# New orders of the same steps on five queues of a one-core attention and quantised feed-forward block

## Chip, core and metric

The kernel runs on one core of a Trainium2 chip. The metric is the device time of one execution in microseconds, the median of several runs; profiles and traces come from one further execution of the same program.

## What is computed

The reference is a "sandwich" block over x of shape 1 x 1024 x 512: an attention layer and a feed-forward layer, each between two layer norms and with a residual. Weights are wq (512 x 4096), wk and wv (512 x 1024), wo (4096 x 512), a feed-forward weight (512 x 512) and its bias. Everything is float32. Cut to what matters:

```python
def attn(x):                                  # 32 heads of 128, 8 KV heads, 4 query heads to each
    q, k, v = rope(x @ wq), rope(x @ wk), x @ wv
    p = softmax(mask(q @ k.T / sqrt(128)))    # causal
    return (p @ v).reshape(1, 1024, 4096) @ wo

def ffn(x):                                   # both operands rounded to the FP4 grid first
    return fp4_per_token(clip(x, -3, 3)) @ fp4_per_group(weight).T + bias

x = x + layernorm(attn(layernorm(x)))
x = x + layernorm(ffn(layernorm(x)))
```

## The kernel before

Each float32 operand of a matmul is split into a high half, rounded to the fp32r type, and a low half, the rest. A product is then three matmuls: high x high, high x low and low x high. ScalarE makes the high halves (casts), VectorE or GpSimd the low ones (subtractions).

The loop runs over the 8 groups of one KV head with its 4 query heads, and it is software-pipelined: a part `first` projects group 0, a `body` runs seven times (it finishes group g and starts group g+1), and a part `last` finishes group 7 and runs the feed-forward layer. The 1024 positions are 8 tiles of 128 queries (t = 0 to 7). What each engine does, and in which order, is written out by hand: ORDERS (line 78) holds one list for each queue and part, each entry a letter and a number, and a function `run` on each engine walks the list. An entry with a ' belongs to the next group. All engines run their lists strictly in order and meet in semaphores only, so an entry that waits holds all behind it on its queue. The same letter on several engines is the same piece of work at its successive stages:

- **P0 to P5**, projections: P0, P1 (queries) and P2 (key and value) for the first half of the positions, P3 to P5 for the second. TensorE (L580, 24 matmuls), VectorE the products of the rotation (L986, L989, L990), GpSimd their sum (L859). **C0 to C5**: ScalarE casts the rotated queries or keys (L741), VectorE subtracts (L1001). **U, V**: the values are transposed (TensorE L588) and split (ScalarE L733, VectorE L996).
- **S0 to S23**, score units: two heads at once in tiles 0 to 3 (S0 to S7), one head in tiles 4 to 7 (S8 to S23). TensorE (L603 to L605), VectorE the masked row maximum (L1012), ScalarE the exponential (L756). **D0 to D23**: VectorE turns the probabilities in 32 x 32 blocks (L1017), SP moves them with four copies to pT (L475). Three buffers `prob` make an exponential wait until the copies of three units before have landed.
- **E0 to E35**, blocks of pT (t, j), numbered along the tiles, so tile 1 begins with E1, tile 2 with E3, then 6, 10, 15, 21, 28: ScalarE the high half (L766), GpSimd the low one (L864). **O0 to O35** on TensorE are the three matmuls of each block with the values (L617 to L619). They add up in `ps_o`, which has one bank, so the first block of a tile waits until VectorE has scaled the tile before (`o_scaled`).
- **R, I, J, O0 to O7** for tile t: VectorE takes reciprocals of the row sums (R, L1023), SP saves them to DRAM (I, L481) and loads them back spread over all partitions (J, L487), VectorE multiplies the tile with them (O, L1033), ScalarE and GpSimd split the result (O, L772 and L869). J of tile t waits for the landing of I and for the scaling of tile t-1, since `inv_b` has one buffer. **W0 to W7**: TensorE multiplies with wo (L632), VectorE adds to y_acc (L1039).
- **K, L**: SP loads pieces of wq, wk, wv (K) and wo (L) for the next group into two staging buffers, ScalarE and GpSimd split them (L710, L848; L718, L852). ScalarE's L0 of the next group waits for W7.
- Feed-forward, in `last`: Z, Y, X quantise, transpose and split the weight; a, c, e are statistics of layer norms, b, d, f what follows them, d also the rounding to the grid (11 VectorE instructions); G and H transpose and multiply the tokens; s stores. The late load (SP `l`) fetches x again and the bias.

PSUM has three slots of two banks that P, S, N, X, G and H take in turn, in TensorE's order: each waits until the use three before it has been read (for S by the exponential, for P0, P1, P3, P4 by the rotation, for P2, P5 by V). Three lines of `values`, `load_inverse` and `place_turned` carry the waits that the prediction follows:

```python
            pe.wait_ge(o_scaled, upto(TILES, G, t - OUT_BANKS + 1))         # values, j == 0
            sp.wait_ge(o_scaled, upto(TILES, G, t - INV_BUFS + 1))          # load_inverse
            act.wait_ge(turned_placed[u % PROB_BUFS], SAVED * upto(TURNS, G, u // PROB_BUFS))   # exponentials
```

Of the kernel before, what the change touches and what calls it, by code (L numbers as in the profile page):

```python
# [76 lines left out]

ORDERS = {
    ("TensorE", "first"): """
        N0' N1' N2' N3' N4' N5' P0' N6' P1' N7' P2' U0' P3' S0' P4' S1' S2' S3' S4' S5' P5' S6' U1' S7' O0'  # L80
# [18 lines left out]
        E4 E5 S8 S9 O1 O2 S10 E6 E7 E8 E9 S11 S12 X0 S13 b0 S14 E10 E11 O3 S15 S16 S17 E12 E13 E14 X1 S18
        E15 S19 E16 O4 b1 E17 E18 S20 S21 E19 E20 S22 E21 b2 E22 b3 X2 d0 E23 E24 E25 S23 d1 E26 O5 E27 E28  # L100
        E29 E30 X3 b4 d2 G0 E31 O6 G1 E32 d3 E33 E34 b5 E35 d4 b6 O7 d5 G2 f0 G3 b7 f1 G4 f2 d6 G5 d7 f3 f4
        G6 G7 f5 f6 f7""",
# [36 lines left out]

# [1059 lines left out]
```

## Time and profile before

| | us |
|---|---|
| median of 3 runs | 1094.75 |
| lowest, highest | 1093.15, 1094.89 |
| the profiled execution, its own time | 1095.76 |
| its span, first to last instruction | 1094.0 |

In the profile PE is TensorE's matmuls and PEld its weight loads, DVE is VectorE, ACT ScalarE, POOL GpSimd, SPq the queue of DMA issues. Times are microseconds from the start of the span. A timeline row gives start, length, engine, line, operation, what is written <- read, shapes, the number of instructions merged, and in square brackets the idle time before it and what ended that. Matmuls overlap in the array, so a matmul's length is more than its distance to the next one. PEclk is the granted share of TensorE's full clock.

### The profile page before, as it was taken

To read this page: it belongs to the slowest core of one execution; us is meant where nothing else is said; L and a number is where in the kernel's file an instruction comes from. 1 tells how busy PE (TensorE), PEld (TensorE's weight loads), DVE (VectorE), ACT (ScalarE), POOL (GpSimd) and SP (SyncE) were. 2 spreads that over 40 slices of the span, in tenths; PEclk is the share of its full clock that TensorE was granted. 3 is DMA by queue.
4 is the path that set the end of the run, shared out by engine and by line. 5 is a ranking of instruction groups with operands and counts; after the bars stand their busy time and mean duration, and the time that the engine had idled before them with its cause. 6 is when DMAs were issued, how large, how long until landed. Compare 5 with 4: busy or idle time off the path is not lost.

```text
span 1094.0 us, 16508 instructions
## 1 busy us (share of the span) xinstructions
PE 946.9 (87%) x4272; PEld 767.7 (70%) x4272; DVE 827.4 (76%) x1343; ACT 528.9 (48%) x1053; POOL 727.3 (66%) x574
## 2 busy tenths in 40 slices
...
GB/s 197 20 58 171 160 106 32 153 146 131 70 93 175 147 101 43 155 166 130 31 126 172 140 75 76 159 174 99 38 158 154 128 55 106 210 92 97 59 10 67
DMA packets 152521, 122.51 MB, mean 112 GB/s; under 512 B 33584, under 2 KB 132144, under 8 KB 152496
## 3 DMA queue, kind: packets, MB, share of 16 engines
...
q14 instruction: 15, 0.12, 0.0%
...
## 4 chain that ended last, share of the span: by engine, by line
issue 26%; POOL 25%; DVE 14%; PE 14%; SPq 9%; DMA 6%; ACT 3%; POOLq 1%; DVEq 0%; ACTq 0%
POOL pT L864 13%; SPq L475 8%; PE ps_s L580 7%; POOL rope_a L859 4%; POOL oT_lo L869 3%; DMA inv_b<-inverses 3%; DMA pT<-prob 3%; POOL wqkv_lo L848 2%; DVE prob L1017 2%; DVE ps_s L1012 2%; DVE rounded L1057 2%; PE ps_r L632 2%; ACT prob L756 2%; PE ps_o L617 1%; PE ps_o L619 1%
## 5 line engine op out<-in xcount | busy, mean ns | idle before, releaser
L864 POOL TENSOR_TENSOR pT<-pT,pT_hi 128x512 fp32r<-128x512 f32 x288 | 381.7, 1341 | 219.3 <-ACT pT_hi L766 219.2
L756 ACT ACTIVATE prob<-ps_s,neg_max 128x128 f32<-128x128 f32 (+7 forms) x256 | 188.6, 739 | 160.8 <-DMA pT<-prob 85.4
L766 ACT CAST pT_hi<-pT 128x512 fp32r<-128x512 f32 x288 | 168.4, 617 | 166.3 <-PE ps_o L619 130.4
L1017 DVE STREAM_TRANSPOSE prob<-prob 128x768 f32<-128x768 f32 (+4 forms) x192 | 184.8, 969 | 72.0 <-ACT prob L756 70.3
L1012 DVE CUSTOM_DVE_ANT_0 ps_s<-ps_s,mask_b 128x128 f32<-128x128 f32 (+7 forms) x256 | 189.2, 770 | 30.2 <-PE ps_s L605 29.0
L617 PE MATMUL ps_o<-pT_hi,v_hi 128*128 128x512 f32 x288 | 126.2, 438 | 75.6 <-DVE o_sb L1033 60.6
L603 PE MATMUL ps_s<-kT_hi,qT_hi 128*128 128x512 f32 (+3 forms) x384 | 138.8, 361 | 18.0 <-DVE rope_b L990 8.1
L604 PE MATMUL ps_s<-kT_lo,qT_hi 128*128 128x512 f32 (+3 forms) x384 | 136.1, 354 | 0.0
L605 PE MATMUL ps_s<-kT_hi,qT_lo 128*128 128x512 f32 (+3 forms) x384 | 135.4, 353 | 0.0
L859 POOL TENSOR_TENSOR rope_a<-rope_a,rope_b 128x1024 f32<-128x1024 f32 (+1 forms) x48 | 106.6, 2221 | 41.3 <-DVE rope_b L990 41.3
L617 PEld LDWEIGHTS ps_o<-pT_hi,v_hi 128*128 128x128 f32 x288 | 57.6, 200 | 97.8 <-issue 39.9
L580 PE MATMUL ps_s<-xT_hi,wqkv_hi 128*128 128x512 f32 x384 | 122.4, 400 | 0.7 <-DVE xT_lo L964 0.7
L580 PE MATMUL ps_s<-xT_hi,wqkv_lo 128*128 128x512 f32 x384 | 121.6, 398 | 0.0
L580 PE MATMUL ps_s<-xT_lo,wqkv_hi 128*128 128x512 f32 x384 | 121.6, 398 | 0.0
L619 PE MATMUL ps_o<-pT,v_hi 128*128 128x512 f32 x288 | 120.9, 420 | 0.0
L1033 DVE TENSOR_TENSOR o_sb<-ps_o,inv_b 128x512 f32<-128x512 f32 x64 | 67.7, 1058 | 69.9 <-DMA inv_b<-inverses 69.8
L618 PE MATMUL ps_o<-pT_hi,v_lo 128*128 128x512 f32 x288 | 119.7, 416 | 0.0
L869 POOL TENSOR_TENSOR oT_lo<-o_sb,oT_hi 128x512 fp32r<-128x512 f32 x64 | 83.3, 1301 | 53.4 <-ACT oT_hi L772 53.2
L632 PE MATMUL ps_r<-wo_hi,oT_hi 128*128 128x512 f32 x256 | 101.8, 397 | 6.1 <-POOL oT_lo L869 3.9
L603 PEld LDWEIGHTS ps_s<-kT_hi,qT_hi 128*128 128x128 f32 x384 | 76.7, 200 | 38.5 <-DVE rope_b L990 11.6
L632 PE MATMUL ps_r<-wo_lo,oT_hi 128*128 128x512 f32 x256 | 100.7, 393 | 0.0
L632 PE MATMUL ps_r<-wo_hi,oT_lo 128*128 128x512 f32 x256 | 100.4, 392 | 0.0
...
## 6 DMA issues: line engine op xcount, KB each, us to landing
pT<-prob SPq DMA_DIRECT2D x192, 128.0 KB, 2.7
pT<-prob SPq DMA_DIRECT2D x192, 96.0 KB, 2.4
...
pT<-prob SPq DMA_DIRECT2D x128, 112.0 KB, 2.5
pT<-prob SPq DMA_DIRECT2D x128, 80.0 KB, 2.2
...
stage<-in_L_attn_wo_dram SPq DMA_DIRECT2D x64, 128.0 KB, 2.8
...
```

Of the source, the lines that this page charges most:

```text
L580: last = nc.tensor.matmul(ps_s[:, s, i * BANK:(i + 1) * BANK], b[:, kt, head * P:(head + 1) * P], a[:, kt, columns], start=m == 0, stop=m ...
L603: nc.tensor.matmul(to, qT_hi[:, h, q_rows], kT_hi[:, c0:c1], start=True, stop=False)
L604: nc.tensor.matmul(to, qT_hi[:, h, q_rows], kT_lo[:, c0:c1], start=False, stop=False)
L605: last = nc.tensor.matmul(to, qT_lo[:, h, q_rows], kT_hi[:, c0:c1], start=False, stop=True)
L617: nc.tensor.matmul(to, v_hi[:, j, :], hi, start=j == 0, stop=False)
L632: last = nc.tensor.matmul(ps_r[:, s, :], a[:, head], b[:, h, :], start=n == 1, stop=n == 3 * REP)
L756: nc.scalar.activation(to[:, i], src, ACT.Exp, bias=neg_max[:, c:c + 1], scale=-1.0, accum_out=row_sum[:, c:c + 1]).then_inc(exp_done, 1)
L766: nc.scalar.copy(by_quad(pT_hi[:, b % HI_BUFS, :]), pT_block(b).bitcast(F32)).then_inc(pT_hi_done, 1)
L859: nc.gpsimd.tensor_tensor(a, a, rope_b[:, 0:width], ALU.add).then_inc(rope_sum, 1)
L864: nc.gpsimd.tensor_tensor(block, block.bitcast(F32), by_quad(pT_hi[:, b % HI_BUFS, :]).bitcast(F32), ALU.subtract).then_inc(pT_lo_done, 1)
L1012: nc.vector.tensor_tensor_reduce(scores, scores, mask_b[:, SEQ - width:SEQ], -1.0, 3.0e38, ALU.add, ALU.min, neg_max[:, c:c + 1]).then_inc ...
L1017: nc.vector.transpose(prob_unit(u), prob_unit(u)).then_inc(prob_turned, 1)
```

## The change

Only ORDERS changes: the lists of all five queues and all three parts are permuted (a few entries move between a body and the part or turn before it: E4 and E5 on ScalarE, E3 on GpSimd, S8 and R3 on VectorE, D7 on SP). No entry is added or dropped, no function is touched, and the semaphore conditions stay the same, except that PSUM slots follow TensorE's new order. The lists of the body and three of the other parts' lists:

```diff
     ("TensorE", "first"): """
-        N0' N1' N2' N3' N4' N5' P0' N6' P1' N7' P2' U0' P3' S0' P4' S1' S2' S3' S4' S5' P5' S6' U1' S7' O0'
+        N0' N1' N2' N3' N4' N5' P0' N6' P1' N7' P2' P3' S0' U0' S1' S2' S3' S4' P4' S5' S6' S7' O0' P5' U1'
         O1' O2' S8' S9' S10'""",
     ("TensorE", "body"): """
-        W0 O3 O4 O5 S11 W1 S12 O6 S13 O7 O8 W2 O9 S14 S15 S16 O10 O11 S17 W3 O12 S18 O13 O14 S19 P0' S20 O15
-        O16 S21 O17 S22 O18 O19 O20 S23 P1' O21 O22 W4 O23 O24 P2' O25 O26 O27 P3' O28 S0' O29 U0' O30 O31
-        W5 P4' S1' O32 O33 S2' W6 S3' O34 O35 S4' S5' P5' W7 S6' U1' O0' S7' O1' O2' S8' S9' S10'""",
+        O3 O4 O5 W0 S11 S12 S13 W1 O6 S14 S15 S16 O7 O8 O9 W2 O10 O11 S17 W3 O12 O13 O14 S18 S19 P0' S20 O15
+        O16 O17 W4 S21 O18 S22 O19 O20 S23 O21 P1' O22 O23 O24 P2' O25 O26 O27 P3' O28 O29 O30 W5 O31 U0'
+        O32 O33 S0' S1' S2' W6 S3' S4' O34 O35 P4' W7 S5' S6' S7' P5' O0' O1' U1' O2' S8' S9' S10'""",
...
     ("ScalarE", "body"): """
-        E4 E5 S8 S9 O1 E6 S10 E7 E8 K0' O2 S11 E9 K1' S12 S13 E10 E11 O3 S14 E12 E13 E14 S15 K2' K3' S16 S17
-        S18 E15 E16 S19 E17 E18 O4 E19 E20 S20 S21 E21 E22 E23 S22 E24 E25 E26 C0' E27 S23 O5 C1' C2' E28
-        E29 E30 U0' E31 V0' E32 E33 O6 C3' E34 S0' E35 S1' S2' S3' O7 E0' S4' S5' C4' E1' E2' U1' L0' L1'
-        C5' V1' S6' O0' L2' S7' L3' E3'""",
+        S8 K0' S9 S10 E6 O1 K1' E7 E8 S11 S12 O2 E9 S13 S14 E10 E11 E12 O3 E13 K2' K3' E14 S15 S16 S17 E15
+        E16 E17 S18 S19 O4 E18 E19 E20 S20 S21 E21 E22 O5 E23 E24 S22 S23 E25 E26 C0' E27 E28 U0' E29 E30
+        C1' C2' E31 E32 E33 E34 V0' O6 E35 S0' S1' S2' S3' C3' S4' O7 E0' L0' L1' E1' S5' S6' L2' S7' E2'
+        L3' U1' C4' O0' C5' E3' V1' E4' E5'""",
...
     ("VectorE", "body"): """
-        S8 R3 O1 S9 S10 W0 D8 D9 D10 O2 S11 W1 D11 S12 S13 D12 W2 R4 O3 S14 D13 S15 D14 D15 S16 S17 D16 W3
-        S18 D17 D18 S19 O4 R5 R6 D19 P0' S20 S21 S22 S23 D20 O5 P1' D21 D22 D23 C0' P2' W4 C1' C2' R7 O6 P3'
-        V0' W5 S0' C3' D0' S1' P4' S2' D1' S3' D2' W6 O7 D3' S4' S5' R0' R1' D4' D5' P5' R2' C4' S6' V1' O0'
-        S7' C5' D6' W7 D7'""",
+        O1 S9 S10 D8 D9 D10 W0 S11 S12 D11 O2 R4 S13 S14 D12 D13 W1 O3 S15 W2 D14 S16 S17 R5 D15 D16 S18 S19
+        W3 D17 O4 D18 D19 R6 P0' S20 S21 D20 O5 S22 S23 D21 D22 D23 R7 C0' P1' P2' W4 O6 C1' C2' P3' V0' W5
+        S0' S1' D0' D1' R0' W6 S2' S3' S4' R1' D2' O7 D3' D4' C3' P4' S5' W7 S6' S7' D5' D6' D7' R2' R3' P5'
+        O0' C4' C5' V1' S8'""",
     ("VectorE", "last"): """
-        S8 S9 O1 R3 D8 S10 W0 D9 Z0 O2 Y0 S11 D10 S12 S13 W1 D11 a0 S14 O3 R4 X0 D12 D13 W2 c0 a1 S15 S16
-        D14 S17 Y1 S18 R5 D15 D16 Y2 D17 O4 D18 X1 S19 W3 S20 D19 a2 a3 S21 c1 D20 S22 S23 D21 Y3 W4 O5 d0
-        D22 D23 c2 c3 R6 R7 X2 a4 d1 X3 W5 O6 d2 c4 a5 d3 W6 a6 c5 e0 O7 d4 c6 W7 a7 e1 e2 d5 c7 e3 d6 e4 d7
-        e5 e6 e7""",
+        O1 S9 S10 D8 D9 W0 Z0 S11 S12 S13 O2 D10 W1 a0 a1 D11 R4 Y0 D12 W2 D13 O3 S14 S15 S16 D14 Y1 R5 X0
+        D15 W3 S17 S18 S19 D16 a2 S20 a3 O4 D17 D18 c0 c1 S21 D19 R6 Y2 D20 D21 S22 S23 W4 X1 O5 D22 Y3 D23
+        d0 c2 c3 a4 O6 W5 d1 X2 X3 c4 a5 R7 d2 W6 a6 c5 e0 d3 c6 O7 e1 d4 W7 a7 e2 d5 e3 c7 d6 e4 d7 e5 e6
+        e7""",
...
     ("GpSimd", "body"): """
-        E3 E4 E5 O1 E6 E7 E8 O2 K0' E9 K1' E10 E11 O3 E12 E13 E14 K2' K3' E15 E16 E17 E18 E19 E20 O4 E21 E22
-        E23 P0' E24 E25 E26 P1' O5 E27 P2' E28 E29 E30 E31 E32 P3' E33 E34 O6 E35 P4' O7 E0' E1' P5' L0' L1'
-        E2' O0' L2' L3'""",
+        E4 E5 K0' O1 K1' E6 E7 E8 E9 O2 E10 E11 E12 O3 E13 E14 K2' K3' E15 E16 E17 O4 E18 P0' E19 E20 E21
+        E22 E23 E24 O5 E25 E26 E27 P1' E28 E29 P2' E30 E31 E32 E33 O6 E34 E35 P3' O7 E0' L0' L1' P4' L2' E1'
+        E2' L3' P5' O0' E3'""",
...
     ("DMA", "body"): """
-        D7 J2 K0' K1' D8 D9 I3 D10 D11 J3 K2' D12 K3' D13 D14 D15 I4 D16 J4 D17 D18 D19 L0' L1' I5 J5 I6 J6
-        D20 D21 D22 D23 I7 J7 D0' D1' D2' D3' I0' D4' D5' J0' I1' L2' I2' L3' J1' D6'""",
+        K0' I3 J2 K1' D8 D9 D10 D11 I4 J3 K2' K3' D12 D13 D14 D15 J4 D16 I5 D17 J5 D18 D19 D20 D21 D22 L0'
+        I6 I7 D23 J6 L1' J7 D0' D1' I0' D2' D3' D4' J0' L2' L3' I1' D5' I2' D6' J1' D7'""",
     ("DMA", "last"): """
-        w0 D7 I3 J2 l0 D8 D9 J3 D10 D11 I4 D12 J4 D13 D14 D15 I5 D16 D17 D18 J5 D19 D20 D21 D22 D23 I6 I7 J6
-        J7 s0 s1 s2 s3 s4 s5 s6 s7""",
+        w0 J2 l0 D8 D9 D10 I3 I4 D11 J3 J4 D12 D13 D14 D15 D16 D17 D18 I5 I6 D19 J5 D20 J6 D21 D22 D23 I7 J7
+        s0 s1 s2 s3 s4 s5 s6 s7""",
```

## Rows read from the trace of the kernel before

**Rows 1.** The page, part 1: busy time of each engine.

```profile
PE 946.9 (87%) x4272; PEld 767.7 (70%) x4272; DVE 827.4 (76%) x1343; ACT 528.9 (48%) x1053; POOL 727.3 (66%) x574
```

**Rows 2.** Windows: length, then busy PE, PEld, DVE, ACT, POOL; PEclk, DMA.

```profile
451.00:570.00 119.00, 110.17 (x502) 90.09 (x500) 87.13 (x138) 62.36 (x126) 83.44 (x59) 0.99 0.48 118
...
928.00:1088.00 160.00, 107.04 (x523) 81.98 (x521) 147.90 (x272) 61.97 (x106) 98.94 (x125) 0.87 0.32 91
```

**Rows 3.** The chain that ended last, in order of time: P3, four turns apart.

```profile
401.03 5.60 PE ps_s L580 x24
...
879.97 5.59 PE ps_s L580 x24
```

**Rows 4.** The waits of PE: total us, times, longest.

```profile
PE ps_o L617 <- DVE o_sb L1033: 60.6, 17, 6.1
PE ps_o L617 <- POOL pT L864: 15.0, 13, 3.6
```

**Rows 5.** Timeline of PE: the end of S16 and the start of O10.

```profile
470.32 0.34 PE L605 MATMUL ps_s<-kT_hi,qT_lo 128*128 128x384 f32 x1
474.01 0.79 PE L617 MATMUL ps_o<-pT_hi,v_hi 128*128 128x512 f32 x1 [3.35 <-DVE o_sb L1033]
```

**Rows 6.** Windows: the 3 us behind that wait (PEclk is third from the end).

```profile
474.00:477.00 3.00, 2.99 (x7) 2.42 (x8) 3.00 (x6) 2.54 (x6) 1.96 (x2) 0.50 0.70 195
```

**Rows 7.** Timeline of SP ahead of O10: I3, D10 and D11, J3.

```profile
463.16 0.36 SPq L481 DMA_DIRECT2D inverses<-row_inv  x1
463.63 5.10 SPq L475 DMA_DIRECT2D pT<-prob  x8
468.93 0.44 SPq L487 DMA_DIRECT2D inv_b<-inverses  x1
```

**Rows 8.** Timeline of DVE: the scaling of tile 3.

```profile
472.72 1.07 DVE L1033 TENSOR_TENSOR o_sb<-ps_o,inv_b 128x512 f32<-128x512 f32 x1 [5.07 <-DMA inv_b<-inverses]
```

**Rows 9.** Timeline of PE: the starts of O1 and S8 of the next group.

```profile
563.91 0.49 PE L617 MATMUL ps_o<-pT_hi,v_hi 128*128 128x512 f32 x1 [2.98 <-DVE o_sb L1033]
...
566.45 0.44 PE L603 MATMUL ps_s<-kT_hi,qT_hi 128*128 128x384 f32 x1 [0.89 <-DVE kT_lo L1001]
```

**Rows 10.** Timelines of DVE and ACT: steps of P3, D5, P5, C4, S6, O0, S7, W7, D7.

```profile
526.79 1.23 DVE L986 TENSOR_TENSOR rope_a<-ps_s,cos_t 128x1024 f32<-128x1024 f32 x1 [1.48 <-PE ps_s L580]
...
553.47 0.98 DVE L1017 STREAM_TRANSPOSE prob<-prob 128x768 f32<-128x768 f32 x1 [1.13 <-ACT prob L756]
554.38 0.68 DVE L986 TENSOR_TENSOR rope_a<-ps_s,cos_t 128x512 f32<-128x512 f32 x1
...
556.58 1.29 DVE L1001 TENSOR_TENSOR qT_lo<-rope_a,qT_hi 128x1024 fp32r<-128x1024 f32 x1
...
560.06 0.69 ACT L756 ACTIVATE prob<-ps_s,neg_max 128x512 f32<-128x512 f32 x1
...
562.73 1.05 DVE L1033 TENSOR_TENSOR o_sb<-ps_o,inv_b 128x512 f32<-128x512 f32 x1 [1.84 <-DMA inv_b<-inverses]
...
564.31 0.73 DVE L1012 CUSTOM_DVE_ANT_0 ps_s<-ps_s,mask_b 128x512 f32<-128x512 f32 x1
...
567.48 0.65 DVE L1039 TENSOR_TENSOR y_acc<-ps_r,y_acc 128x512 f32<-128x512 f32 x1
568.05 1.22 DVE L1017 STREAM_TRANSPOSE prob<-prob 128x1024 f32<-128x1024 f32 x1
```

**Rows 11.** The page, part 6: the copies of D, us from issue to landing last.

```profile
pT<-prob SPq DMA_DIRECT2D x192, 128.0 KB, 2.7
```

**Rows 12.** Timelines of POOL and DVE: E27, C0; E0; P5's sum.

```profile
517.85 2.29 POOL L864 TENSOR_TENSOR pT<-pT,pT_hi 128x512 fp32r<-128x512 f32 x1
...
516.66 2.33 DVE L1001 TENSOR_TENSOR qT_lo<-rope_a,qT_hi 128x1024 fp32r<-128x1024 f32 x1
...
550.46 1.30 POOL L864 TENSOR_TENSOR pT<-pT,pT_hi 128x512 fp32r<-128x512 f32 x1
...
556.75 2.27 POOL L859 TENSOR_TENSOR rope_a<-rope_a,rope_b 128x512 f32<-128x512 f32 x1
```

More of the change, by code:

```diff
@@ L85 @@
-        W5 P4' S1' O32 O33 S2' W6 S3' O34 O35 S4' S5' P5' W7 S6' U1' O0' S7' O1' O2' S8' S9' S10'""",
+        O3 O4 O5 W0 S11 S12 S13 W1 O6 S14 S15 S16 O7 O8 O9 W2 O10 O11 S17 W3 O12 O13 O14 S18 S19 P0' S20 O15
+        O16 O17 W4 S21 O18 S22 O19 O20 S23 O21 P1' O22 O23 O24 P2' O25 O26 O27 P3' O28 O29 O30 W5 O31 U0'
+        O32 O33 S0' S1' S2' W6 S3' S4' O34 O35 P4' W7 S5' S6' S7' P5' O0' O1' U1' O2' S8' S9' S10'""",
     ("TensorE", "last"): """
-        W0 S11 O3 S12 O4 O5 W1 O6 S13 O7 O8 S14 O9 X0 W2 S15 S16 S17 O10 S18 S19 W3 X1 O11 O12 O13 O14 O15
@@ L88 @@
-        S20 S21 S22 S23 X2 O16 O17 O18 W4 O19 O20 O21 O22 O23 O24 O25 G0 X3 W5 O26 O27 G1 O28 O29 H0 G2 O30
-        O31 W6 O32 G3 O33 O34 O35 H1 W7 H2 G4 H3 H4 G5 G6 H5 H6 G7 H7""",
+        W0 O3 O4 O5 S11 S12 S13 W1 W2 O6 S14 S15 S16 O7 O8 O9 X0 O10 W3 O11 S17 S18 S19 S20 O12 O13 O14 S21
+        O15 X1 W4 S22 S23 O16 O17 O18 O19 O20 X2 O21 O22 O23 O24 O25 O26 W5 G0 O27 X3 O28 O29 O30 G1 H0 W6
+        G2 H1 O31 O32 O33 O34 O35 H2 G3 W7 G4 H3 H4 G5 G6 H5 H6 G7 H7""",
     ("ScalarE", "first"): """
-        K0' K1' N0' K2' N1' N2' K3' N3' L0' N4' N5' N6' N7' C0' L1' U0' C1' V0' C2' S0' C3' S1' S2' S3' L2'
@@ L92 @@
-        C4' L3' S4' E0' S5' U1' E1' E2' V1' C5' S6' O0' S7' E3'""",
+        K0' K1' N0' K2' N1' N2' K3' N3' N4' N5' N6' N7' L0' C0' U0' C1' C2' L1' V0' L2' L3' S0' S1' S2' C3'
+        S3' E0' S4' S5' S6' E1' E2' C4' S7' U1' V1' O0' C5' E3' E4' E5'""",
     ("ScalarE", "body"): """
-        E4 E5 S8 S9 O1 E6 S10 E7 E8 K0' O2 S11 E9 K1' S12 S13 E10 E11 O3 S14 E12 E13 E14 S15 K2' K3' S16 S17
-        S18 E15 E16 S19 E17 E18 O4 E19 E20 S20 S21 E21 E22 E23 S22 E24 E25 E26 C0' E27 S23 O5 C1' C2' E28
@@ L98 @@
     ("ScalarE", "last"): """
[L99 to L102, printed above, removed]
+        S8 S9 S10 E6 E7 E8 O1 O2 S11 S12 S13 E9 E10 O3 S14 S15 X0 E11 S16 b0 E12 E13 S17 E14 E15 b1 E16 S18
+        E17 S19 E18 O4 b2 b3 X1 S20 S21 E19 E20 E21 E22 E23 S22 E24 O5 E25 S23 E26 d0 E27 E28 X2 E29 E30 d1
@@ L103 @@
+        b4 X3 O6 G0 E31 E32 d2 E33 b5 d3 G1 G2 E34 E35 b6 O7 d4 f0 f1 d5 G3 G4 f2 b7 d6 d7 G5 f3 f4 G6 G7 f5
+        f6 f7""",
     ("VectorE", "first"): """
-        A0' A1' A2' A3' B0' B1' B2' A4' A5' B3' B4' B5' N0' N1' N2' N3' A6' A7' B6' B7' N4' I0' N5' P0' N6'
-        P1' C0' N7' P2' C1' C2' V0' P3' S0' D0' P4' S1' S2' S3' D1' C3' D2' R0' S4' D3' C4' S5' R1' D4' P5'
-        D5' S6' R2' S7' O0' V1' C5' D6' D7'""",
+        A0' A1' B0' A2' B1' B2' A3' A4' A5' B3' B4' N0' B5' N1' N2' N3' N4' A6' A7' I0' B6' B7' N5' P0' N6'
@@ L107 @@
+        P1' N7' C0' P2' C1' C2' P3' V0' S0' S1' S2' D0' D1' D2' S3' S4' C3' R0' D3' R1' P4' S5' S6' D4' D5'
+        O0' S7' D6' R2' P5' D7' C4' C5' V1' R3' S8'""",
     ("VectorE", "body"): """
-        S8 R3 O1 S9 S10 W0 D8 D9 D10 O2 S11 W1 D11 S12 S13 D12 W2 R4 O3 S14 D13 S15 D14 D15 S16 S17 D16 W3
-        S18 D17 D18 S19 O4 R5 R6 D19 P0' S20 S21 S22 S23 D20 O5 P1' D21 D22 D23 C0' P2' W4 C1' C2' R7 O6 P3'
-        V0' W5 S0' C3' D0' S1' P4' S2' D1' S3' D2' W6 O7 D3' S4' S5' R0' R1' D4' D5' P5' R2' C4' S6' V1' O0'
@@ L117 @@
+        e7""",
     ("GpSimd", "first"): """
-        A0' A1' K0' A2' K1' A3' A4' A5' K2' K3' A6' A7' L0' M0' P0' P1' L1' P2' P3' P4' E0' E1' P5' E2' L2'
-        O0' L3'""",
+        A0' A1' K0' A2' K1' A3' A4' A5' K2' K3' A6' A7' P0' L0' P1' P2' L1' M0' P3' E0' P4' L2' L3' E1' P5'
+        E2' O0' E3'""",
     ("GpSimd", "body"): """
-        E3 E4 E5 O1 E6 E7 E8 O2 K0' E9 K1' E10 E11 O3 E12 E13 E14 K2' K3' E15 E16 E17 E18 E19 E20 O4 E21 E22
-        E23 P0' E24 E25 E26 P1' O5 E27 P2' E28 E29 E30 E31 E32 P3' E33 E34 O6 E35 P4' O7 E0' E1' P5' L0' L1'
```

10 lines of the change are left out of this document (5 added, 5 removed).

## The prediction

> **What bounds it now.** I read the busy shares first: TensorE is busy 87% of the span, no other engine above 76% [rows 1]. The windows by stage then split the run: one turn of the loop has TensorE busy 110.2 of 119 us, while from the start of the last part (928 us) VectorE is busy 147.9 of 160 us and TensorE only 107.0 [rows 2]. So there are two bounds, TensorE in the loop and VectorE behind it. The chain of work gives the period of a turn: P3 starts at 401.03 and, four turns later, at 879.97 us, so 119.7 us [rows 3]. About 9.4 us of that is TensorE idle, and only this can be won in the loop. The waits name its causes: for VectorE's scaling of a finished tile (o_sb) 60.6 us, for the low halves of the probabilities 15.0 [rows 4], all others less.
>
> The timeline shows the largest wait. O10, the first block of tile 4, needs the only bank of ps_o back from the scaling of tile 3 (VectorE's O3). TensorE stands from 470.66 to 474.01, 3.35 us, and behind that the granted clock is 0.50, the 1.2 GHz level [rows 5, 6]: seven matmuls fill the 3 us in which 13 fit at 0.23, another 1.5 us. Why O3 was late is on SP's queue: I3 went out at 463.16, then the eight copies of D10 and D11, then J3 at 468.93 [rows 7]; VectorE sat idle for 5.07 us until J3 had landed, at 472.7, with S14 and D13 stuck behind O3 [rows 8]. The second wait is O1, 2.98 us, for O0's scaling, then 0.89 us at S8 for kT_lo [rows 9]. W0 (0.65), S22 (0.72) and O27 (0.27) make up the rest.
>
> **The change, part by part.** Nothing is added or removed; each moved step keeps its instructions, DMAs and waits. A TensorE step is priced by P3, 24 matmuls in 5.60 us, 0.23 each [rows 3]: O 0.7, W 2.8, P 5.6, scores in proportion to their columns.
>
> *I3 and J3 (SP).* I3 moves ahead of J2, K1 and D8 to D11. J3 stays behind D11 and gets I4 in front of it. Before O10 the body holds the same TensorE work in both orders: W0 to W2 8.3, O3 to O9 4.8, S11 to S16 6.3, 19.4 us. SP's new list up to J3 is K0 1.4, I3 0.4, J2 0.4, K1 1.4, D8 to D11 4 x 2.55 (eight copies took 5.10 [rows 7]), I4 0.4: 14.2 us. With the landing (3.8 from issue to VectorE's start [rows 7, 8]) and the scaling 1.1 that is 19.3 us after SP enters the body. SP enters when D7 is out, and D7 waits for J1, and that for O0's scaling: about 3 us after it. TensorE enters after O1, U1, O2, S8 to S10 and their stalls, 4.5 to 6 us after it. So the scaling is ready some 1.5 to 2.5 us before TensorE asks, and W2, now between O9 and O10, covers the part of it that needs O9 itself. Gain 3.4 us and the 1.5 us of slow clock: **-4.9**. If J3 is 4 us late the gain is only about 1; bounds -4.9 and -1.
>
> *P5, O0, O1 (VectorE, TensorE).* S6, S7 and W7 go ahead of P5, so behind P5 TensorE has only O0 (0.7) before O1 needs O0's scaling. VectorE has to run P5's three products (0.68 to 0.69 each, 2.1) and O0 (1.05) [rows 10] with 0.5 of hand-over: a stall of 2.9 us where 2.98 stood. **0**. The bound below is zero stall (-3), if O0 could pass P5; its place in the queue excludes that. The bound above is P5 starting late: VectorE now has S5, W7, S6, S7, D5, D6, D7, R2, R3 ahead of it. From the end of P4's matmuls these and P4 take 3.7 + 1.1 + 0.65 + 1.35 + 1.35 + 0.98 + 1.23 + 1.22 + 0.3 = 11.9 us (P4 three products of 1.23, S6 and S7 two heads of 0.7, W7, D5 and D7 as shown [rows 10]); TensorE needs W7, S5, S6, S7, P5, 12.2 us. That is no slack. D7 also needs S7's two exponentials (0.69 each [rows 10]), and ScalarE has L2, with its load, in front of those. I take 0, bound +2.
>
> *C5 and S8.* From the end of P5 on VectorE: GpSimd's sum, ScalarE's cast 0.6, C4 1.29, C5. The sum took 2.27 us here [rows 12]. TensorE has O1, U1, O2 to cover. I get 1 to 2 us of waiting for 0.89: **+0.6**.
>
> *W4, P4 and other TensorE moves.* S22 now has W4 and O17 more between itself and P0, so its 0.72 goes; W0 moves behind O3 to O5, which wait on O1's scaling instead, J1 landing about when S10 ends: 0.1 worse. O27 keeps half. O6 and O21 come up to 0.4 and 0.2 us before their scalings are done. Together **-0.3**.
>
> *K0 on ScalarE* now stands before S9, S10 and E6, and its load is issued last of the old body. S9 then waits some 2 us for it. S12 needs S9's bank about 3.5 us later, so that slack hides it; without it every microsecond counts.
>
> One turn: -4.9 + 0 + 0.6 - 0.3 = -4.6 us, seven turns **-32**.
>
> *First part.* P4 goes behind S1 to S4 and P5 behind O0: O1's stall is covered by P5, but S1 now waits for V0, which stands behind P3's rotation on VectorE (3.7 us), and S8 for C5. I take 0, bounds -4 and +4.
>
> *Last part.* Nearly all of it is VectorE's own work, which no order removes; it is idle 12.1 of 160 us [rows 2]. The new order brings S11 to S13 and O2 before Y0 and fills the wait for the late load. I take **-3**, bounds -8 and +6, the latter because durations depend on the neighbour.
>
> That dependence shows in the rows: GpSimd's E takes 1.30 us alone and 2.29 us when VectorE's C0 runs, and C0 then takes 2.33 us [rows 12]. The Trainium skill, "SBUF — State Buffer", section "Who interferes with whom", says that the two share a port pair, taken whole for an instruction, and that the second one blocks fully. The two rows agree with it: both steps are a microsecond longer. By this rule an order made with fixed durations is late wherever it brings two such steps together, which speaks against this change; the time that would give is the first rival's.
>
> **The sum** against the profiled execution's own 1095.76 us (span 1094.0 and 1.76 around it; 1.0 above the median 1094.75): 1095.8 - 32 - 3 = **1061 us**. The bounds of the parts give it a range of its own of 1046 to 1076.
>
> **Rivals.** *Collisions eat half.* The order puts C4, C5, V1 of VectorE beside P5, O0, E3 of GpSimd, at the place without slack. Each of two more collisions costs about 1 us by the difference 2.29 - 1.30 [rows 12]; a late J3 does the same. A turn then wins 2.3 us, no gain behind the loop: 1095.8 - 16 = 1080. For it: the loop's casts already collide. Against: as many collisions are in the period of before.
>
> *A new wait in VectorE's queue (slower).* D7 stands before P5, so a late exponential of S7 holds P5, and through it O0, O1, C5, S8, J1, D7's copies and K0 behind them. S7's exponential waits for ScalarE's L2, L2 for its load, that load for GpSimd's L0 and, on SP, for J0 in front of it. A load of inverses took 3.8 us to arrive [rows 7, 8], the copies of D take 2.7 [rows 11], so one slip passes on. It decides from 4.6 us late in each turn; at 6.5 us it costs 1.9 a turn, 13 in all, 1109 us. Against: L2's load has some 1 us of slack, and the slip would have to be five times that.
>
> *TensorE nearly without idle time.* If O0's inverse is there early and the clock never falls, a turn wins 8 of the 9.4 us: 1037. Against: P5 and O0 follow each other on VectorE.
>
> *No effect.* Another step of the single ps_o bank (O6, O15, O21) becomes late by what O10 wins: 1095.
>
> **Chances.** My forecast 0.55, collisions 0.20, slower 0.12, nearly no idle time 0.10, no effect 0.03. A measurement here can tell about 0.2% (2 us) from no change. Faster by more: 0.55 + 0.10 + 0.19 = 0.84; within: 0.04; slower: 0.12. The range 1034 to 1094 takes in the forecast, the collisions and the best case, and leaves out the slower one and the fringe.
>
> **What would show it.** Right: P3's starts 115 us apart; no idle time ahead of O10 and none of the slow matmuls behind it; J3 landing before O9 ends; O1 still waiting some 3 us for o_sb, right behind P5; VectorE idle less than 12 us in the last part. Wrong: P5's products on VectorE starting more than 1 us behind P5's last matmul, an O10 that still waits, S12 waiting for ScalarE behind K0, or a period over 118 us.

## The result and the profile after

| | before | after |
|---|---|---|
| median of the runs, us | 1094.82 | 1045.45 |
| lowest, highest | 1093.15, 1099.11 | 1044.95, 1047.2 |
| span of the profiled execution | 1094.0 | 1045.4 |

The ratio is 0.955 (95% interval 0.952 to 0.958): 49 us less, where 35 were forecast. The busy times of the page answer [rows 1]:

```profile
PE 938.4 (90%) x4272; PEld 761.7 (73%) x4272; DVE 840.8 (80%) x1343; ACT 528.4 (51%) x1053; POOL 734.7 (70%) x574
```

The same instructions, and yet TensorE is busy 8.5 us less, VectorE 13.4 more and GpSimd 7.4 more. The first is the clock: 15.6 us less in the loop, but 7.5 more behind it, where the granted clock fell from 0.87 to 0.82. In the other two the same steps last longer beside each other: of the 15 us that VectorE gains in the loop 13.3 are in its subtractions (L1001), C2 above all (0.68 us before, 1.76 after) and C3 (1.23 and 2.03), while products, row maxima and scalings last as before. The windows show a turn and the last part, as [rows 2] did:

```profile
451.00:564.00 113.00, 108.67 (x502) 88.98 (x501) 89.98 (x139) 62.15 (x127) 84.31 (x59) 1.00 0.49 125
881.00:1040.00 159.00, 113.01 (x520) 85.58 (x518) 147.36 (x270) 60.91 (x104) 95.75 (x123) 0.83 0.30 84
```

A turn lasts 113.0 us with 4.3 of TensorE idle, where it was 119 with 8.8. The last part is as long as it was, although TensorE is slower in it. P3 stands four turns apart in the chain of before [rows 3]; in the chain of after P5 does, at

```profile
413.64 5.84 PE ps_s L580 x24
...
866.40 5.84 PE ps_s L580 x24
```

that is 113.2 us a turn. To divide the run alike in both kernels I cut it at TensorE's end of S10, ahead of which the same work is done in either order: first part 87.1 before and 89.0 after, seven turns 843.4 and 792.9, last part 163.5 and 163.5. So **all of the gain is in the loop**, 50.5 us or 7.2 a turn. The first part's 2 us come and go: kernels below with the same first part had 86.7 to 89.8. The windows over the seven turns, of before and of after:

```profile
87.00:930.40 843.40, 781.37 (x3502) 638.72 (x3501) 614.85 (x968) 436.15 (x884) 583.21 (x407) 0.97 0.48 118
```
```profile
89.00:881.90 792.90, 765.75 (x3502) 627.88 (x3502) 629.90 (x967) 434.99 (x882) 590.51 (x407) 0.99 0.49 125
```

TensorE's idle time falls from 62.0 to 27.1 us, 5.0 a turn, and its busy time by 15.6, 2.2 a turn, with the mean granted clock up from 0.97 to 0.99. PE's waits in those turns of after account for nearly all of the idle time that is left:

```profile
PE ps_o L617 <- DVE o_sb L1033: 20.9, 13, 2.7
PE ps_o L617 <- POOL pT L864: 3.3, 8, 0.4
PE ps_s L603 <- DVE kT_lo L1001: 2.9, 4, 0.9
```

The 20.9 are O1's 2.66 in each of seven turns and some 0.4 at O3; nothing is left of O10. Of the 3.3 for GpSimd 0.4 a turn stand at O30, whose low half E30 now runs beside VectorE's C1 and C2 and takes 2.15 us instead of 1.3. In PE's timeline O9, W2 and O10 now follow without a gap ([rows 5] had 3.35 us there); shown are the end of O9, W2's first and last matmul and O10's first:

```profile
558.60 0.40 PE L619 MATMUL ps_o<-pT,v_hi 128*128 128x512 f32 x1
558.84 0.39 PE L632 MATMUL ps_r<-wo_hi,oT_hi 128*128 128x512 f32 x1
...
561.36 0.39 PE L632 MATMUL ps_r<-wo_hi,oT_lo 128*128 128x512 f32 x1
561.58 0.39 PE L617 MATMUL ps_o<-pT_hi,v_hi 128*128 128x512 f32 x1
```

SP's J3 of the same turn and VectorE's O3, which answer to [rows 7, 8]:

```profile
555.72 0.33 SPq L487 DMA_DIRECT2D inv_b<-inverses  x1
```
```profile
559.54 1.07 DVE L1033 TENSOR_TENSOR o_sb<-ps_o,inv_b 128x512 f32<-128x512 f32 x1 [1.41 <-DMA inv_b<-inverses]
```

J3 went out 3.8 us before the scaling began; it landed a little after O9's end, not before it. The scaling ends at 560.61 under W2, 1.0 us before TensorE asks for the bank.

Where did J3's lead come from? It stands behind D11 on SP in the old list as in the new one. Measured from the end of TensorE's S10, J3 goes out 18.6 us later before and 14.0 after (mean of seven), and J2 already 3.7 and 0.3. So 3.4 of the 4.6 us are won ahead of J2, at the end of the turn before: there the old list has J1, then a wait for D6, D6 and D7, then J2, and the new one has D6 done ahead of J1. Shown are J1, the D copies behind it and J2, of before (S10 ends at 451.14) and of after (541.67):

```profile
444.98 0.51 SPq L487 DMA_DIRECT2D inv_b<-inverses  x1
448.13 5.58 SPq L475 DMA_DIRECT2D pT<-prob  x8
454.04 0.33 SPq L487 DMA_DIRECT2D inv_b<-inverses  x1
```
```profile
535.69 0.33 SPq L487 DMA_DIRECT2D inv_b<-inverses  x1
536.14 2.49 SPq L475 DMA_DIRECT2D pT<-prob  x4
...
541.97 0.33 SPq L487 DMA_DIRECT2D inv_b<-inverses  x1
```

Then the end of the turn on PE and on VectorE ([rows 9, 10] for before): O1 and S8; P5's first product, O0, C4, C5.

```profile
535.80 0.49 PE L617 MATMUL ps_o<-pT_hi,v_hi 128*128 128x512 f32 x1 [2.66 <-DVE o_sb L1033]
...
538.76 0.44 PE L603 MATMUL ps_s<-kT_hi,qT_hi 128*128 128x384 f32 x1 [0.86 <-DVE kT_lo L1001]
```
```profile
532.47 0.69 DVE L986 TENSOR_TENSOR rope_a<-ps_s,cos_t 128x512 f32<-128x512 f32 x1 [0.47 <-PE ps_s L580]
...
534.60 1.07 DVE L1033 TENSOR_TENSOR o_sb<-ps_o,inv_b 128x512 f32<-128x512 f32 x1
535.58 1.42 DVE L1001 TENSOR_TENSOR qT_lo<-rope_a,qT_hi 128x1024 fp32r<-128x1024 f32 x1
536.93 1.77 DVE L1001 TENSOR_TENSOR kT_lo<-rope_a,kT_hi 128x512 fp32r<-128x512 f32 x1
```

VectorE waited 0.47 us for P5, so nine entries ahead of it made nothing late; in the seven turns that slack is 0.5 to 0.6 us. O0's scaling follows the products at once. Before, it waited 1.7 to 2.7 us in each turn for its inverse, as in [rows 10].

### The profile page after: what moved, and what is told of

It reads as the page before. It is cut to its first block, busy times and chain, and to the rows that moved or that the text cites. A ratio compares the mean times of both kernels' runs of the same rounds, so it can differ in the third digit from the quotient of the medians.

```text
span 1045.4 us, 16505 instructions
## 1 busy us (share of the span) xinstructions
PE 938.4 (90%) x4272; PEld 761.7 (73%) x4272; DVE 840.8 (80%) x1343; ACT 528.4 (51%) x1053; POOL 734.7 (70%) x574
## 4 chain that ended last, share of the span: by engine, by line
PE 35%; POOL 25%; issue 20%; DVE 15%; SPq 2%; DMA 2%; ACT 1%; POOLq 1%; DVEq 0%; ACTq 0%
POOL pT L864 15%; PE ps_s L580 11%; PE ps_r L632 9%; POOL oT_lo L869 3%; PE ps_s L603 3%; PE ps_s L604 3%; POOL wqkv_lo L848 3%; PE ps_s L605 3%; POOL rope_a L859 2%; PE ps_o L617 2%; PE ps_o L619 2%; PE ps_o L618 2%; DVE rounded L1057 2%; DVE prob L1017 2%; SPq L475 1%
## 5 line engine op out<-in xcount | busy, mean ns | idle before, releaser
L864 POOL TENSOR_TENSOR pT<-pT,pT_hi 128x512 fp32r<-128x512 f32 x288 | 396.1, 1399 | 113.9 <-ACT pT_hi L766 113.8
L766 ACT CAST pT_hi<-pT 128x512 fp32r<-128x512 f32 x288 | 173.4, 619 | 148.0 <-PE ps_o L619 84.5
L617 PE MATMUL ps_o<-pT_hi,v_hi 128*128 128x512 f32 x288 | 122.6, 426 | 34.4 <-DVE o_sb L1033 21.3
L869 POOL TENSOR_TENSOR oT_lo<-o_sb,oT_hi 128x512 fp32r<-128x512 f32 x64 | 86.3, 1349 | 86.9 <-ACT oT_hi L772 86.9
L603 PE MATMUL ps_s<-kT_hi,qT_hi 128*128 128x512 f32 (+3 forms) x384 | 134.3, 350 | 11.5 <-DVE kT_lo L1001 4.7
L604 PE MATMUL ps_s<-kT_lo,qT_hi 128*128 128x512 f32 (+3 forms) x384 | 133.1, 347 | 0.0
L859 POOL TENSOR_TENSOR rope_a<-rope_a,rope_b 128x1024 f32<-128x1024 f32 (+1 forms) x48 | 98.5, 2051 | 37.9 <-DVE rope_b L990 37.8
L619 PE MATMUL ps_o<-pT,v_hi 128*128 128x512 f32 x288 | 117.8, 409 | 0.0
L618 PE MATMUL ps_o<-pT_hi,v_lo 128*128 128x512 f32 x288 | 116.7, 405 | 0.0
L580 PEld LDWEIGHTS ps_s<-xT_hi,wqkv_hi 128*128 128x128 f32 x384 | 71.6, 189 | 19.1 <-ACT prob L756 3.3
```

The source lines that it names most:

```text
L580: last = nc.tensor.matmul(ps_s[:, s, i * BANK:(i + 1) * BANK], b[:, kt, head * P:(head + 1) * P], a[:, kt, columns], start=m == 0, stop=m ...
L603: nc.tensor.matmul(to, qT_hi[:, h, q_rows], kT_hi[:, c0:c1], start=True, stop=False)
L604: nc.tensor.matmul(to, qT_hi[:, h, q_rows], kT_lo[:, c0:c1], start=False, stop=False)
L617: nc.tensor.matmul(to, v_hi[:, j, :], hi, start=j == 0, stop=False)
L619: nc.tensor.matmul(to, v_hi[:, j, :], lo, start=False, stop=j == t).then_inc(pv_done, 1)
L766: nc.scalar.copy(by_quad(pT_hi[:, b % HI_BUFS, :]), pT_block(b).bitcast(F32)).then_inc(pT_hi_done, 1)
```

## The experiments

Each is the kernel after with the edit shown, except one. A turn is compared with the 113.3 us of after (792.9 / 7). Ratios are to the kernel before on the same chip, where it took 1096 to 1102 us; they compare better than the times do.

### Where the inverse comes from: SP's order and W2

**J3 behind K2 and K3** (SP, body):

```diff
-... I4 J3 K2' K3' D12 ...
+... I4 K2' K3' J3 D12 ...
```

> SP's list of the body alone: J3 goes behind K2 and K3, 2.9 us later, and nothing else in a turn does. In the changed kernel O3's scaling ends 1.0 us before TensorE asks for O10 (560.6 against 561.6). Theory A (J3's landing is what O10 would wait for): O10 waits 1.8 to 2.0 us a turn, with the clock behind it 2 to 3, so 14 to 21 us more than 1045: 1059 to 1066. Theory B (as the run with D6 behind J1 suggests, a later SP shows elsewhere first, at W1 and O6, and O10 has more slack than that): under 1052.

Measured 1076.2 us, ratio 0.980 [0.977, 0.983]; O10 waits in every turn, 2.2 to 3.5 us, mean 2.9, and a turn is 3.9 longer. O10 in the fourth turn:

```profile
464.94 0.49 PE L617 MATMUL ps_o<-pT_hi,v_hi 128*128 128x512 f32 x1 [2.16 <-DVE o_sb L1033]
```

J3 goes out 3.2 us later and lands 3.8 later (mean), and most of the old wait is back: the time at which J3 goes out decides O10's wait. The slack that after has there is what TensorE's asking leaves behind the end of the scaling, 0.6 to 1.4 us. The wait is longer than forecast because the landing is later by more than the issue. The rest of the 3.9 us is a slower clock, and mostly not behind O10, where it stays full in four turns, but behind O1, where it is 0.50 to 0.79.

**W2 back ahead of O9** (TensorE, body):

```diff
-... O7 O8 O9 W2 O10 ...
+... O7 O8 W2 O9 O10 ...
```

> TensorE's list of the body alone: W2 goes back between O8 and O9, so O10 follows O9 directly. Theory A (O3's scaling, 1.07 us plus hand-over behind O9's end, is hidden by W2): O9 ends at about 561.8, O3 at 563.0, O10 waits 1.4 to 1.6 us a turn, too short for the clock to matter much: 1055 to 1058 against 1045.5. Theory B (only J3's landing sets O10, and that is unchanged): 1045 to 1047.

1059.8 us, ratio 0.967 [0.964, 0.970]. O10 waits 1.33 or 1.34 us in each turn, right behind the scaling that can't start before O9:

```profile
456.89 0.49 PE L617 MATMUL ps_o<-pT_hi,v_hi 128*128 128x512 f32 x1 [1.33 <-DVE o_sb L1033]
```

A turn is 1.9 longer. So W2's place is the other part of the gain at O10: with the inverse early, the scaling itself still has to be covered. Behind these waits the clock stays full in all seven turns.

**I3 back behind D9** (SP, body):

```diff
-K0' I3 J2 K1' D8 D9 D10 ...
+K0' J2 K1' D8 D9 I3 D10 ...
```

> SP's list of the body alone: I3 goes back behind D9, to its old place, 2 us of landing ahead of J3's turn. Theory A (J3 goes out when D11 and I4 are out, whenever I3 was): no change, 1045 to 1047. Theory B (the early I3 is what makes J3 early, as the prediction's list of moves has it): J3 later, O10 waits again, 1052 or more.

1052.0 us, ratio 0.960 [0.957, 0.962], spans 1048.0 against 1045.4; a turn is 0.4 longer, and O10 does not wait. J3 goes out 0.7 us later, which the slack takes up. The early I3, the first move that the prediction names, does little by itself.

**The old kernel with J3 early** (before, SP's body):

```diff
-... I3 D10 D11 J3 K2' ...
+... I3 J3 D10 D11 K2' ...
```

> The kernel before with one swap in SP's body: J3 right behind I3, ahead of D10 and D11. Theory A (two chains end at O10: J3 to the scaling, and D11 to the block's halves, so one swap only moves the delay to the other): J3 lands 3.3 us earlier, D10 and D11 go out 2.5 us later, E10 is ready at about 474.5 where O10 started at 474.0; no gain, 1090 to 1100. Theory B (J3's place on SP's queue is the whole cause of the wait): 3.4 us and the slow clock's 1.5 a turn won, 1060 to 1072.

1107.5 us, ratio 1.009 [1.007, 1.011]: 0.9% slower. O10 waits 1.3 to 2.2 us instead of 3.2 to 3.7, and no longer for the scaling but for GpSimd's low half of its block, as theory A said; and S16 now waits 0.4 to 2.9 us for ScalarE, whose exponential stands behind the later D10 and D11. One swap in the old order moves the delay to a second chain; an early J3 is not enough there.

**D6 behind J1** (SP, body):

```diff
-... D5' I2' D6' J1' D7'
+... D5' I2' J1' D6' D7'
```

> SP's list of the body alone: D6 goes behind J1 (I2 J1 D6 D7 instead of I2 D6 J1 D7). J1 keeps its time, since it waits for O0's scaling anyway, and SP enters the next turn one group of four copies, 2.5 us, later. Theory A (the new order wins because SP is ahead of TensorE at the head of a turn, so that J3 lands before TensorE asks for O10): J3 lands at about 561.7 instead of 559.2, O3 ends at about 563.1, TensorE is through with W2 at 561.6, so O10 waits 1.6 to 1.8 us and the clock may fall behind it (another 0 to 1.5): 11 to 23 us more than the changed kernel's 1045.5, so 1057 to 1068. Theory B (TensorE's own new order makes the gain, SP has slack): 1045 to 1048.

1057.2 us, ratio 0.965 [0.963, 0.968], a turn 1.1 longer. The time is what theory A gave, by another way: O10 does not wait (0.06 us once). J3 goes out only 1.3 us later in the mean, not 2.5, so this move alone is a part of the 4.6 us. K0's load lands later, and ScalarE stands in front of S9:

```profile
548.25 0.88 ACT L710 CAST wqkv_hi<-stage 128x768 fp32r<-128x768 f32 x1 [3.35 <-DMA stage<-in_L_attn_wv_dram]
549.03 0.80 ACT L756 ACTIVATE prob<-ps_s,neg_max 128x640 f32<-128x640 f32 x1
```

O1 on ScalarE and GpSimd follows later, and TensorE waits a little at W1 (0.2 to 0.4) and O6 (0.1 to 0.5). O9 ends about a microsecond later too, so the later J3 does not reach O10. That the time fitted theory A was a coincidence. The run does not refute that SP's lead brings J3 in time; it takes away too little of the lead to test that.

### Behind P5: who holds O1 and S8

**GpSimd's O0 behind E3** (body):

```diff
-... L3' P5' O0' E3'
+... L3' P5' E3' O0'
```

> The changed kernel with one swap on GpSimd: the low half of O0 behind that of E3, so that it no longer runs beside VectorE's C5, which takes 1.77 us there and about 0.7 where GpSimd is idle. Theory A (the two block each other): C5 falls to 0.7 to 0.9, S8's wait of 0.86 us goes to 0.1 or less, O3's stays, 0.5 to 0.8 us a turn, 1040 to 1043. Theory B (C5's length is its own and S8 waits for ScalarE's cast): S8's wait stays, 1045 to 1047.

C5 takes 0.69 us instead of 1.77, and S8 waits in no turn:

```profile
533.97 1.43 DVE L1001 TENSOR_TENSOR qT_lo<-rope_a,qT_hi 128x1024 fp32r<-128x1024 f32 x1
535.32 0.69 DVE L1001 TENSOR_TENSOR kT_lo<-rope_a,kT_hi 128x512 fp32r<-128x512 f32 x1
```

But the time is 1049.2 us, ratio 0.955 [0.954, 0.957], and the seven turns are 792.1 against 792.9: nothing won. The turns show why. The third and the fifth, where the clock behind O1 stays full, take 111.9 us, 1.1 to 1.2 less than in after. In the fourth and the sixth O3 waits 0.8 at their start instead of 0.4, O1, U1 and O2 run at the 1.2 GHz level behind O1's wait, and the turns take 113.6 and 115.0 against 113.0 and 113.8. The collision is shown; what avoiding it wins in two turns is lost in the turns behind them, to O3's wait and the slower clock. The Trainium skill, "SBUF — State Buffer", section "Who interferes with whom", says that a VectorE instruction with two inputs in SBUF contends with a GpSimd instruction that reads SBUF, and that the order of issue decides which of the two blocks. The order of after agrees: GpSimd's O0, issued at 536.46 while C4 ran to 537.00, took 1.70 instead of 1.30, and C5 ended 0.54 after O0:

```profile
536.46 1.70 POOL L869 TENSOR_TENSOR oT_lo<-o_sb,oT_hi 128x512 fp32r<-128x512 f32 x1 [0.54 <-ACT oT_hi L772]
```

**O0 ahead of P5** (TensorE and VectorE, body):

```diff
 TensorE
-... S7' P5' O0' O1' ...
+... S7' O0' P5' O1' ...
 VectorE
-... R3' P5' O0' C4' ...
+... R3' O0' P5' C4' ...
```

> The changed kernel with O0 ahead of P5 on TensorE and on VectorE, so that O1's 2.66 us of waiting is covered by P5. Theory A (C5, behind P5 on VectorE, GpSimd and ScalarE, then ends the stall: it needs 5 us from P5's end, TensorE has O1, U1, O2 to fill 1.8): O1's wait goes, S8's grows from 0.86 to about 2.6, O3's goes, some 1 us a turn, 1036 to 1041. Theory B (the whole wait is won): 2.7 us a turn, 1025 to 1030.

1061.1 us, ratio 0.966 [0.965, 0.968], a turn 1.7 longer. O1's wait goes, as theory A said (at most 0.46 stays), but S8 waits 4.0 to 4.2 instead of 2.6:

```profile
543.98 0.69 PE L603 MATMUL ps_s<-kT_hi,qT_hi 128*128 128x384 f32 x1 [4.04 <-DVE kT_lo L1001]
```
```profile
539.85 2.30 POOL L859 TENSOR_TENSOR rope_a<-rope_a,rope_b 128x512 f32<-128x512 f32 x1 [0.73 <-DVE rope_b L990]
```

GpSimd's sum of P5 now meets C4 and takes 2.30, not 1.27, and ScalarE's cast and C5 follow it. So the chain behind P5 was longer than the stall at O1, and here one long stall is worse than the two short ones.

**C4 ahead of P5 as well** (VectorE and ScalarE, with O0 ahead of P5 on TensorE):

```diff
 VectorE
-... D5' D6' D7' R2' R3' P5' O0' C4' C5' V1' S8'
+... D5' D6' R2' R3' O0' C4' P5' C5' D7' V1' S8'
 ScalarE
-... S7' E2' L3' U1' C4' O0' C5' ...
+... S7' E2' L3' C4' O0' U1' C5' ...
```

> The order with O0 ahead of P5 took O1's wait away and put 4.1 us at S8, as C4 ran beside GpSimd's sum of P5 (2.30) and C5 was late. Here O0 is ahead of P5 on TensorE, and VectorE has D5, D6, R2, R3, O0, C4, P5, C5, D7: C4 runs while TensorE makes P5, D7 behind C5; ScalarE has C4 and O0 ahead of U1. Theory A (the place behind P5 is a chain P5, sum, cast, C5 that TensorE must wait for, and the collision made it longer): the sum takes 1.27 again, O1 waits under 0.3, S8 waits 2.8 to 3.3 us instead of 2.66 + 0.86 = 3.5; the turn is 0 to 0.7 shorter, 1041 to 1046 us. Rival B (VectorE is full between P4 and P5, so C4 and O0 make P5 late by what they take): P5's products start 1 us or more behind P5's last matmul, S8 waits over 4, 1052 us or more.

1067.7 us, ratio 0.969 [0.966, 0.972]. The sum is short again (1.26), but C4 had to wait for ScalarE, P5's products began 1.2 us behind P5's matmuls, and S8 waits 4.3 to 4.4. Rival B: the queue has no room ahead of P5.

**S7 behind P5** (the work that TensorE lacks there; SP issues D7 behind K0):

```diff
 TensorE
-... S5' S6' S7' P5' O0' O1' ...
+... S5' S6' P5' O0' S7' O1' ...
 VectorE
-... S6' S7' D5' D6' D7' R2' R3' P5' O0' C4' C5' V1' S8'
+... S6' D5' D6' R2' C4' P5' O0' S7' C5' V1' D7' R3' S8'
 ScalarE
-... S6' L2' S7' E2' L3' U1' C4' O0' C5' E3' V1' ...
+... S6' L2' E2' L3' C4' U1' O0' C5' S7' V1' E3' ...
```

> What TensorE lacks behind P5 is work that does not depend on P5 or on O0. Here S7 (1.4 us) goes from before P5 to between O0 and O1; VectorE has S6, D5, D6, R2, C4, P5, O0, S7, C5, V1, D7, R3; SP issues D7 behind K0, so that the load for ScalarE's K0 isn't late. Theory A (the two stalls shrink by the work put in their place): O1 waits 1.0 to 1.8 instead of 2.66, S8 0 to 0.9, no wait at S9 to S11 behind the later D7; a turn is 0.8 to 2 shorter, 1031 to 1040 us. Rival B (D7, some 2 to 5 us later, makes S10's exponential or E6 to E9 late, through the three buffers prob, and TensorE waits at S13 or O6 instead): the stalls behind P5 fall as said, but new ones of 1 us or more stand at S13, O6 or W1, 1046 to 1056 us.

1064.9 us, ratio 0.967 [0.964, 0.969]. Neither theory: O1 waits 3.1 to 4.8, longer than before the edit, since VectorE's C4 waited for its cast ahead of P5 and made P5's products 1.9 late. My own order was at fault, so the next kernel takes **C4 behind V1** and is otherwise the same:

```diff
-... R2' C4' P5' O0' S7' C5' V1' D7' R3' S8'
+... R2' P5' O0' S7' C5' V1' C4' D7' R3' S8'
```

> As the order with S7 behind P5, but VectorE's C4 stands behind C5 and V1 instead of ahead of P5, where it waited for ScalarE's cast (ended 1.5 us behind P5's first matmuls' end) and made P5's products 1.9 us late. Theory A (only C4 was in the way): P5's products start within 0.1 us of P5's last matmul, O0's scaling ends 3.3 us behind it, so O1 waits 1.0 to 1.5 instead of 2.66, S8 0.1 to 1.0; a turn is 1 to 2 shorter than 113.2, 1032 to 1040 us. Rival B (the later D7, landing some 8 us behind P5's end, makes S10's exponential and through it TensorE late at S12, S13 or O6): O1 waits 1.0 to 1.5, but 1.5 us or more stand at O3, O6 or S12, 1046 to 1055 us.

1071.0 us, ratio 0.975 [0.972, 0.978]. O1 waits 1.28 in each turn, as theory A said, but S8 waits 4.6 to 5.3, for C4:

```profile
545.31 0.69 DVE L1012 CUSTOM_DVE_ANT_0 ps_s<-ps_s,mask_b 128x512 f32<-128x512 f32 x1
...
547.62 1.10 DVE L1001 TENSOR_TENSOR kT_lo<-rope_a,kT_hi 128x512 fp32r<-128x512 f32 x1 [0.91 <-ACT kT_hi L741]
549.44 0.69 DVE L996 TENSOR_TENSOR v_lo<-ps_s,v_hi 128x512 fp32r<-128x512 f32 x1 [0.72 <-ACT v_hi L733]
550.05 2.30 DVE L1001 TENSOR_TENSOR qT_lo<-rope_a,qT_hi 128x1024 fp32r<-128x1024 f32 x1
```

I had taken S8 to need only the rotated queries of its own head; it waits for C4 too. Together these four say what bounds the place: between P5's last matmul and S8, VectorE must do P5's products, O0, C4 and C5. By the rows of after that is 4.5 us to C4's end (532.47 to 537.00) and 0.7 for a C5 without collision, 5.2, while TensorE has 3.0 us of its own between O0's start at 532.27 and S8's at 538.76, less the two waits. What is put into VectorE's queue there comes on top. Whether an order with less than the 3.5 us of after exists stays open; none of these is faster than after.

### W4, and the last part

**TensorE's W4 back behind P1 and O22** (body):

```diff
-... O15 O16 O17 W4 S21 O18 S22 O19 O20 S23 O21 P1' O22 O23 ...
+... O15 O16 S21 O17 S22 O18 O19 O20 S23 P1' O21 O22 W4 O23 ...
```

> The loop won 7.2 us a turn where -4.6 was forecast; the waits of S22 (0.6 to 0.9), O27, W0 and S16 went too, which the forecast put at -0.3 together. Here only TensorE's list of the body changes: W4 goes back behind P1 and O22, and S21, O17, S22, P1, O21 stand as before. Theory A (the order of W4 is what covers P0's rotation ahead of S22): S22 waits 0.6 to 0.9 us for rope_b again in each turn and nothing else moves, so a turn is 0.6 to 1.2 longer with the slower clock behind the wait, 1049 to 1054 us. Rival B (S22's wait went because P0 comes earlier or later against VectorE for another reason): S22 waits under 0.2 and the time stays at 1045 to 1047.

1094.7 us, ratio 0.994 [0.991, 0.998]: nearly the whole gain is gone, and both theories fall. S22 waits only once (0.2). Instead O23 waits 2.57 us in every turn and O19 0.8 to 1.4, for GpSimd; GpSimd waits for ScalarE, and ScalarE for W4 itself. The three timelines in that order:

```profile
506.23 0.79 PE L617 MATMUL ps_o<-pT_hi,v_hi 128*128 128x512 f32 x1 [2.57 <-POOL pT L864]
```
```profile
504.91 1.26 POOL L864 TENSOR_TENSOR pT<-pT,pT_hi 128x512 fp32r<-128x512 f32 x1 [10.90 <-ACT pT_hi L766]
```
```profile
491.32 0.62 ACT L766 CAST pT_hi<-pT 128x512 fp32r<-128x512 f32 x1 [0.29 <-PE ps_o L619]
503.69 0.62 ACT L772 CAST oT_hi<-o_sb 128x512 fp32r<-128x512 f32 x1 [11.75 <-PE ps_r L632]
504.22 1.13 ACT L766 CAST pT_hi<-pT 128x512 fp32r<-128x512 f32 x2
```

The 11.75 us are ScalarE's O5, which writes `oT_hi`. There is one such buffer, and `copy_out` waits (L770) until W4 has read tile 4 from it. In the old lists O5 stands behind S23 on ScalarE and W4 behind O22 on TensorE; in the new ones both are earlier, O5 ahead of E23. With W4 alone put back, O5 holds E23, S22 and all behind them. So this run does not price W4's move, and which move removed S22's old wait stays open. It shows that the moves on two queues are one move, and what half of it costs: 6.5 us a turn.

**The last part in its old order** (the loop new):

```diff
-("TensorE", "last"): W0 O3 O4 O5 S11 S12 S13 W1 W2 O6 ...
+("TensorE", "last"): W0 S11 O3 S12 O4 O5 W1 O6 S13 O7 ...
```

and so on every queue, with E4, E5, S8, R3, E3 and D7 left where the new body has them.

> The part behind the loop takes the order of the kernel before on all five queues (without the entries that the new body has already done); first part and loop stay new. Theory A (the last part is VectorE's own work; its new order wins nothing, as the two traces' 163.8 and 163.7 us from TensorE's last entry of the loop to the end say): 1044 to 1047. Theory B (the prediction's 3 us, or more, because the old order meets a state it was not made for): 1048 to 1054.

1050.1 us, ratio 0.959 [0.956, 0.961], with a span of 1042.8 in the profiled execution; its last part takes 163.2 us against 163.5. The intervals overlap with that of after, so the new order of the last part wins nothing that can be seen. In the profiles of all kernels here the new order takes 162.8 to 166.9 us and the old one 163.2 to 166.0.

## The prediction, point by point

What bounded the loop, and that TensorE's idle time and its slow clock could be won there, held. The largest term of the sum, O10's wait, was right; the loop as a whole won 18 us more than forecast, and the last part's 3 us did not come. The sum's own range of 1046 to 1076 does not follow from its bounds: added up as they stand they give about 1031 to 1115, and the median lies just under the narrower range. Per turn, by the gaps of PE's timeline, mean of seven:

| term | forecast | measured |
|---|---|---|
| O10's wait | -3.4 | -3.4 (3.42 to 0) |
| slow clock | -1.5 | -2.2 |
| O1 | 0 | -0.8 (3.42 to 2.66) |
| S8 | +0.6 | -0.1 (0.50 to 0.42) |
| S22, W0, O27 and S16, against O3, O30, O6, O21 | -0.3 | -0.7 (1.52 to 0.79) |
| sum | -4.6 | -7.2 |

- **I3 and J3: right in size, partly wrong in the reason.** O10's wait is gone in all turns. The bound of 4 us late was not met. SP's list up to J3 took 17.1 us in the turn shown (538.63 to 555.72), not the 14.2 of the sum, which left out that SP also stands between its entries (and the sum's 19.3 should read 19.1 by its own terms). So J3 landed about at O9's end rather than before it, and the slack was 0.6 to 1.4 us, not 1.5 to 2.5. An earlier J3 and W2's place did it (the first two experiments); I3's place did not, and J3's lead came mostly from the end of the turn before.
- **The clock term was mis-sized** by the choice of one turn. It had 110.2 us of busy TensorE, but of the seven turns of before three have 110.0 to 110.6 and four 112.3 to 112.8; the mean is 111.6, and 109.4 in after. The turn read was the best of the seven. In the same way TensorE's idle time was 8.9 us a turn, not 9.4.
- **P5, O0, O1: right for that turn, not for the mean.** 2.9 was forecast and 2.66 measured, right behind P5 on VectorE, and VectorE's slack there was 0.5 us where I had taken none. But O1's wait of before ranged from 2.9 to 5.2, since O0's scaling waited for its inverse; taking 2.98 hid 0.8 a turn. That the two waits are nearly alike in that turn is chance: their causes differ.
- **C5 and S8: wrong.** 1 to 2 us of waiting were forecast, 0.86 in three turns, 0.36 in one and none in three were measured. In the three without it the clock behind O1 is 0.50 to 0.66: slower matmuls fill the same time. C5 did collide, with GpSimd's O0 (1.77 us), but in before it took 1.45 already.
- **W4 and the rest: too small.** S22's, W0's, O27's and S16's waits are gone, 1.5 us a turn; O6 and O21 never waited, O3 and O30 do, 0.4 each. No run here takes these four apart. That W4's move has a partner on ScalarE I did not see: the reading of W4 looked at TensorE and VectorE only.
- **K0 ahead of S9**: its slack is there, and is short; a K0 later by a copy costs 1.1 a turn.
- **First part 0**: within its 2 to 3 us of scatter. **Last part -3: wrong**, it is 0 between the two profiles. VectorE is idle 11.6 of 159 us there, under the 12 that were to show it, and the part is no shorter for it.
- **The rivals.** Collisions are there, 13.4 us more of busy VectorE and 7.4 of GpSimd, but most fall where TensorE does not wait: behind C2 and C3 it has no wait of its own, and only E30's shows, as 0.4 us a turn at O30. That rival had the premise right and the consequence wrong. D7 did not hold P5.
